# Ternary comparisons of a weight piece moved from VectorE (leaves 4 and 6) to GpSimd (leaf 7)

### Which function is being tuned?

```python
def step(St, inp):                       # 512 steps, 16 heads, state 128x128 per head
    kt, qt, vt, at, bt = inp
    Sk = jnp.einsum('bhij,bhj->bhi', St, kt)
    err = Sk - vt
    Sn = at[..., None] * St - (bt[..., None] * err)[..., None] * kt[:, :, None, :]
    ot = jnp.einsum('bhij,bhj->bhi', Sn, qt)
    return (Sn, ot)
...
def ternary_quant(W):
    scale = jnp.mean(jnp.abs(W))
    q = jnp.clip(jnp.round(W / (scale + 1e-08)), -1.0, 1.0) * scale
    return W + jax.lax.stop_gradient(q - W)
...
z = x_flat @ ternary_quant(W_syn).T + b_syn      # W_syn 1024x256
...                                              # the largest values of each row are kept
out = hidden @ ternary_quant(W_out).T + b_out    # W_out 256x1024
out = layernorm(x + out, gamma, beta)
```

### What does the change do?

Both comparisons leave VectorE's program and are issued by GpSimd in leaf 7 of the same chunk, ahead of its three operations on the piece. GpSimd takes over the waits for the thresholds, the piece and the `tern` count. VectorE gets one wait before it first writes the buffer that shares memory with the comparisons' tiles.

```diff
             if has_out(n):
                 if n == FIRST_OUT and s == 0:
                     dve.wait_ge(sig["gate_out"], 16 * (GROUPS - 1) + 16)
+                    dve.wait_ge(sig["tern"], 5 * (2 * PIECES - 1) + 2)
...
-        def compared(k, l):
...
-                nc.vector.tensor_scalar(tern[0][:, :], w, thr[:, 1, i:i + 1], thr[:, 0, i:i + 1], ALU.is_gt, ALU.mult).then_inc(sig["tern"], 1)
-            else:
-                nc.vector.tensor_scalar(tern[1][:, :], w, thr[:, 2, i:i + 1], thr[:, 0, i:i + 1], ALU.is_lt, ALU.mult).then_inc(sig["tern"], 1)
...
-                if 0 <= c - TERNARY < 2 * PIECES and l in (4, 6):
-                    compared(c - TERNARY, l)
...
         def ternary(k):
-            w = piece[k % 4][:, :]
+            i, w = k // PIECES, piece[k % 4][:, :]
             up, down = tern[0][:, :], tern[1][:, :]
+            if k == 0:
+                pool.wait_ge(sig["thr"], 3)
+            if k in (0, 4, 6):
+                number = 2 + k // 4 + k // 6
+                pool.wait_ge(sig["piece_in"][number % 2], (128, 96, 160)[number - 2])
+            if k > 0:
+                pool.wait_ge(sig["tern"], 5 * k)
+            nc.gpsimd.tensor_scalar(up, w, thr[:, 1, i:i + 1], thr[:, 0, i:i + 1], ALU.is_gt, ALU.mult).then_inc(sig["tern"], 1)
+            nc.gpsimd.tensor_scalar(down, w, thr[:, 2, i:i + 1], thr[:, 0, i:i + 1], ALU.is_lt, ALU.mult).then_inc(sig["tern"], 1)
             pool.wait_ge(sig["tern"], 5 * k + 2)
             nc.gpsimd.tensor_tensor(up, up, down, ALU.subtract).then_inc(sig["tern"], 1)
```

### What does the profiler show before the change?

How to read it: one execution, slowest core, us unless ns; L and a number is a source line. 1 busy time by engine, 2 the same in 40 slices (tenths; PEclk the granted TensorE clock), 3 DMA queues, 4 the chain that set the end, 5 groups by cost and what they waited for, 6 DMA issues and landing times.

```text
span 688.8 us, 16528 instructions; the slowest of 8 cores (682.7 to 688.8 us)
## 1 busy us (share of the span) xinstructions
PE 610.4 (89%) x5982; PEld 440.2 (64%) x5982; DVE 507.4 (74%) x1303; ACT 296.8 (43%) x906; POOL 389.1 (56%) x477
## 2 busy tenths in 40 slices
PE   5979898799989989999999898989998989999954
PEld 2444444567868667687786776757675757678643
DVE  3598999875757867768677787776869687743594
ACT  2886786755735344433434343333333324120101
POOL 8083946743737477685776866845574839440000
PEclk9999999989999999999999999999999999989986
DMA  8149787776175362463634523324040300450000
GB/s 254 44 112 316 206 278 236 202 220 216 37 205 145 124 215 85 147 166 109 217 109 124 177 70 123 115 71 169 2 169 2 143 33 13 140 199 1 0 0 9
DMA packets 50484, 89.64 MB, mean 130 GB/s; under 512 B 3922, under 2 KB 32083, under 8 KB 48100
## 3 DMA queue, kind: packets, MB, share of 16 engines
q1 hardware_dynamic: 50404, 88.58, 40.9%
HBM read 63.40 MB, written 24.84 MB: 128 GB/s over the span
## 4 chain that ended last, share of the span: by engine, by line
PE 48%; issue 17%; POOL 15%; DVE 13%; ACT 3%; DMA 2%; SPq 1%; POOLq 0%; DVEq 0%; ACTq 0%
PE ps L856 16%; DVE p_gp L1233 5%; PE ps L851 4%; PE ps L898 4%; PE ps L218 2%; PE ps L836 2%; POOL p_pr L405 2%; PE ps L862 2%; DVE p_top L1792 2%; DVE p_zw L1798 2%; PE ps L880 2%; PE ps L921 2%; POOL p_vr L395 2%; POOL p_wd L1408 2%; POOL p_pq L1408 2%
## 5 line engine op out<-in xcount | busy, mean ns | idle before, releaser
L1408 POOL TENSOR_TENSOR p_wd<-p_wd,p_rows 128x128 f32<-128x128 f32 (+2 forms) x95 | 107.5, 1132 | 85.1 <-DVE p_wd L1233 82.7
L856 PE MATMUL ps<-p_wd,p_gp 128*128 128x128 f32 x672 | 112.2, 288 | 0.0
L218 PE MATMUL ps<-p_xT,p_w 128*128 128x512 f32 (+1 forms) x256 | 96.4, 531 | 11.5 <-DMA p_w<-wpack 8.0
L1233 DVE TENSOR_TENSOR p_gp<-ps,keep_mn 128x256 f32<-128x256 f32 x224 | 101.7, 490 | 3.6 <-PE ps L851 3.6
L1096 ACT ACTIVATE p_rows<-ps 128x128 f32<-128x128 f32 (+1 forms) x128 | 39.5, 309 | 143.8 <-PE ps L836 143.1
L856 PEld LDWEIGHTS ps<-p_wd,p_gp 128*128 128x128 f32 x672 | 89.3, 192 | 14.7 <-issue 10.3
L305 DVE SCALAR_TENSOR_TENSOR p_y<-ps,p_cw,p_y 128x511 f32<-128x511 f32 (+2 forms) x144 | 79.4, 603 | 14.0 <-ACT p_y L248 13.7
L218 PEld LDWEIGHTS ps<-p_xT,p_w 128*128 128x128 f32 x256 | 46.7, 196 | 62.2 <-issue 54.3
L1237 DVE SCALAR_TENSOR_TENSOR p_u<-ps,keep_sc,p_ru 128x128 f32<-128x128 f32 x128 | 44.6, 349 | 42.8 <-PE ps L856 41.3
L1408 POOL TENSOR_TENSOR p_state<-p_state,p_decay 128x512 f32<-128x512 f32 x56 | 72.1, 1288 | 0.0
L1237 DVE SCALAR_TENSOR_TENSOR p_first<-ps,keep_sc,p_rows 128x128 f32<-128x128 f32 x128 | 45.5, 355 | 30.8 <-PE ps L856 24.0
(11 more groups left out here) (201 smaller groups left out, 1243.3 us busy)
## 6 DMA issues: line engine op xcount, KB each, us to landing
p_decay<-scratch_ac SPq DMA_DIRECT2D x14, 1024.0 KB, 5.4
p_w<-wpack SPq DMA_DIRECT2D x16, 512.0 KB, 11.2
p_ia<-scratch_ia SPq DMA_DIRECT2D x14, 512.0 KB, 4.1
p_ke<-scratch_ke SPq DMA_DIRECT2D x14, 512.0 KB, 4.9
p_rows<-scratch_al SPq DMA_DIRECT2D x104, 64.0 KB
scratch_ia<-p_ia SPq DMA_DIRECT2D x2, 2048.0 KB, 9.6
scratch_ke<-p_ke SPq DMA_DIRECT2D x2, 2048.0 KB, 12.0
scratch_ia<-p_ia SPq DMA_DIRECT2D x2, 1792.0 KB, 7.3
```

The source lines that it names most:

```text
L218: mm = nc.tensor.matmul(ps[:, BANK[u], 0:n], w[hg % 2][:, what, k, hh, :], xT[:, k, lo:S], start=(k == 0), stop=(k == KT - 1))
L856: return nc.tensor.matmul(out, lhsT, rhs, start=False, stop=True, skip_group_check=True)
L1233: mul = lambda o, a, b: nc.vector.tensor_tensor(o, a, b, ALU.mult)
L1408: mul = lambda o, a, b: nc.gpsimd.tensor_tensor(o, a, b, ALU.mult)
```

### How fast was the old version?

| | before |
|---|---|
| median of three runs | 692.28 us (692.15 to 706.71) |
| the profiled execution | 690.82 us |
| its span, slowest core | 688.8 us (cores: 682.7 to 688.8) |
| TensorE matmul busy | 610.4 us, 89% |
| VectorE busy | 507.4 us, 74% |
| GpSimd busy | 389.1 us, 56% |
| ScalarE busy | 296.8 us, 43% |
| chain that ended last | PE 48%, issue 17%, POOL 15%, DVE 13% |

### Did it help?

New time over old: 1.0191, so slower.

| | before | changed |
|---|---|---|
| median | 692.21 us (691.79 to 706.71, 4 runs) | 705.62 us (702.18 to 707.81, 4 runs) |
| ratio | | 1.0191, 95% interval 1.014 to 1.0243 |
| the profiled execution | 690.82 us | 705.64 us |
| its span, slowest core | 688.8 us | 703.8 us (cores: 693.7 to 703.8) |

The kernel is 13.4 us slower, beyond its interval; whether by more than 2% isn't decided. The prediction was 687.2 us. In the last experiment some cores, of the kernel before too, had a mean granted clock near 0.94 instead of 0.97 in most executions, so that one is read from its profiled execution and not from its median. Each experiment's ratio is to the kernel before as it ran beside it.

A forecast was written before the change was run, and what follows sets the result against it. TensorE's in-order queue was taken to set the pace, with short waits on VectorE. 692.3 - 5.6 gained + 0.5 given back = 687.2 us, range 684.5 to 693.0 us, with chance 0.91 for within 2%.

The forecast's parts named there:

- the gap: End of the chunk on GpSimd: idle 3.10 us, waiting for VectorE, to be filled by the two comparison passes.
- 0.5 us given back: All chunks together: 0.5 us allowed for loss to later GpSimd work or to VectorE running beside it.
- VectorE's gain: Eight chunks, comparison in leaf 6 taken from VectorE: 5.6 us gained, all on the path; leaf 4 gives nothing.
- The split: Gain by chunk: about 1.25 us in each of four long chunks, 0.15 us in each of four short ones.
- the 1.25: Gain in each long chunk, a little under TensorE's 1.32 us idle for `first` in chunk 10.
- The two comparisons read for it: VectorE's comparisons given as chunk 10 (1.62 us, TensorE idles 1.32) and chunk 4 (0.54 us, idles 0.24).
- The price of the pair: GpSimd's two added passes over 128x512 in each chunk: an estimated 2.4 to 4.3 us together.
- most or all of the pair fits: End of the chunk: GpSimd's two passes fit its 3.10 us idle time, as its next work isn't needed at once.
- The slower end that was named: Passes of 4.3 us overrun the gap by 5.5 us in eight chunks: about 730 us; slower by over 2%, chance 0.07.

The follow-up runs named there:

- the last experiment: The changed kernel with eight extra 128x128 products in TensorE's queue in leaf 1 of chunks 4, 9, 10 and 11; profiled execution 698.52 us, ratio 1.011.

### Why was the prediction wrong?

Main cause: the two passes take GpSimd 4.16 us, and the gap that they were meant to fill is 2.4 to 3.1 us. So GpSimd's three operations on the piece and its subtraction into `p_pd`, which starts 1.2 to 1.9 us later than before, run into the start of the next chunk. There they hold up VectorE's operations with two inputs in SBUF, and `p_pd` itself is needed at once. The eight boundaries behind the passes cost 10.6 us (chunks 3 to 11 of the changed kernel take 258.6 us with extra products on TensorE that hold its clock up, and 247.9 us with no comparisons on either engine), against 6.0 us that VectorE gives back; and in the new waits TensorE's granted clock falls, which adds about 3 us to a chunk, twice on the slowest core. The prediction had 5.6 us gained and 0.5 us given back, 687.2 us; the kernel takes 705.6 us.

- VectorE's gain, 5.6 us: right in its sum. With both comparisons left out on both engines the kernel took 688.0 us (ratio 0.991), and chunks 3 to 11 were 6.0 us shorter. The split was off. The comparison in leaf 4 was held to be free; with that one alone on VectorE, chunk 3 took 26.67 us, and 26.33 us without, so it cost 0.34 us, and the one in leaf 6 gave 0.89 us (27.56 - 26.67) and not 1.25. In a chunk without gate products the two together are worth 1.23 us, so that the 1.25 came out near is luck. The two comparisons read for it are of chunks 6 and 8, not 4 and 10, but each is of the kind that it was taken for.
- The price of the pair, 2.4 to 4.3 us: right, 4.16 us, at the top.
- The step that failed: "what it does next is not needed at once, so most or all of the pair fits", with 0.5 us given back. Three things were missed.
- First, the gap's follower is on the path. GpSimd's subtraction into `p_pd` releases two copies on ScalarE, and TensorE's next transposes wait for these and for what ScalarE does behind them. With fills that write and read nothing in place of the passes, 4.01 us at each boundary, VectorE ran undisturbed, and the boundaries still cost 7.2 us.
- Second, what the passes push back holds up VectorE while it runs beside it. The two subtractions into `p_z` at a chunk's start took 0.50 us together before and 1.57 us in chunk 7 of the changed kernel, the product into `p_wd` 0.31 us before, 0.87 us there and 1.33 us in chunk 9; over the kernel VectorE is busy 505.5 us, against 494.1 us with no comparisons on either engine. With one comparison on GpSimd, 2.08 us, its queue had 1.34 us to spare, and still `p_z` took 0.89 to 1.60 us and the kernel was no faster than before (ratio 1.002). The prediction named "VectorE running beside it" and put it, with all else, at 0.5 us in all. The Trainium skill, page "SBUF — State Buffer", section "Who interferes with whom", says that a VectorE instruction with two SBUF inputs contends with a GpSimd instruction that reads SBUF and not with one that only writes it. The trace agrees: 0.49 us for the two `p_z` beside fills, 1.57 us beside GpSimd's operations on the piece.
- These two overlap, and 7.2 us isn't a share of the 10.6. In the changed kernel VectorE comes first: in chunk 7 of the slowest core the chunk's 1.23 us are lost by the second leaf's `u`, and TensorE's waits there are for VectorE alone. In chunk 9 the waits for ScalarE (0.24 and 0.42 us) come on top.
- Third, the gap was read from the kernel before and taken as fixed. It is what VectorE and TensorE leave over: with the comparisons gone it was 2.42 us instead of 3.11 in the chunks that gained most. There the pair overruns by 1.7 us (4.16 - 2.42), and with the clock held up chunks 9 and 10 lost 1.73 and 1.76 us (28.07 - 26.34, 28.08 - 26.32); with VectorE's comparisons kept beside the pair, and the gap at 3.1 us, they lost 1.21 to 1.23 us each.
- The clock was no part of the prediction. In chunk 9 of the slowest core TensorE idled 0.66, 0.37, 0.24 and 0.42 us within 3.0 us; from there the granted clock is 0.50 for 6.8 us, the lower of its two levels, and the same 16 matmuls took 2.08 us instead of 1.16. The mean of the chunk is 0.89. With eight products more in the first of these waits it is 1.00, and the chunk takes 28.1 us and not 31.0.
- The slower end that was named, 730 us, needed passes of 4.3 us each. Its mechanism, an overrun of the gap that holds the next chunk's first leaves, is what came, but at 2.08 us a pass, with an overrun of 1.1 to 1.7 us instead of 5.5.

Chunks 3 to 11 account for 10.6 us of the slowest core (264.48 - 253.92). Its span differs by 15.5 us from the same core's before; the other 5 us lie in stretches that the change doesn't touch and that differ between cores and executions (chunk 2 took 27.3 to 31.2 us in one execution before). Of these, 1.5 us lie behind the last boundary, where the mean granted clock is 0.89 and was 0.91. Why the others are longer in this execution stays open.

### What carries over to other kernels?

Before an idle time is filled, ask what the engine does when it ends, who waits for that, and whether the idle time shrinks once the other half of the change works; an engine that waits for another at a boundary is not free if its next operation releases a third. Price work moved from VectorE to GpSimd by what it, and the GpSimd work that it pushes back, does to VectorE's two-input operations beside it, as well as by its own duration. Small new waits of TensorE can cost more than their length (here waits of 1.7 us in all, and about 3 us more at the lower clock), so look at the granted clock by stage.

### What did the runs show of the hardware?

- A comparison with a multiplication, 128x512 in fp32 with both scalars from SBUF, takes 2.08 us on GpSimd, 1.6 times its 1.27 us for an operation on two tensors. On VectorE the one in leaf 6 takes 0.54 us in chunks 4 to 7 of the kernel before; in chunk 8 it took 1.62 us, and ended 0.29 us after the GpSimd operation beside it (386.79 + 1.62 against 386.31 + 1.81).
- GpSimd's fills of 128x512 (0.53 us each) don't hold VectorE's operations with two inputs in SBUF (0.49 us for the two `p_z`); its operations that read tensors do, until about 0.15 us after they end (1.57 us).
- The granted clock fell to 0.50 after four waits of 0.24 to 0.66 us in a row, in the same chunk on some cores and not on others; with eight products in the longest of them it stayed at 1.00 in that chunk on all eight cores of one execution. On one core it fell in chunk 5 too, behind waits of 0.23, 0.21 and 0.37 us.
- A product of two 128x128 fp32 tiles is recorded as two matmuls of about 0.12 us: 32 products more raised the count from 5982 to 6046. So the 16 matmuls of the gate in a chunk are eight products.
